# The low halves of the feed-forward weights move from GpSimd to VectorE in a gated attention block

## What was changed

GpSimd's three loops over low halves are taken out. VectorE makes the low half of first-weight tile 2 behind that of tile 1, all eight up low halves in the order chunk 0, then chunk 1, and the eight down low halves in pairs between the splits of the hidden tiles.

```diff
-FIRST_LOW_POOL = [2]
-UP_LOW_POOL, UP_LOW_DVE = [(0, 1), (0, 0), (0, 2), (0, 3), (1, 0)], [(1, 1), (1, 2), (1, 3)]
-DOWN_LOW_POOL, DOWN_LOW_DVE = [0, 1, 2, 3, 4, 5], [6, 7]
...
-            for k in FIRST_LOW_POOL:
-                pool.wait_ge(first_high[k], 1)
-                nc.gpsimd.tensor_tensor(first_split[:, 1, k], first_w[:, k], first_split[:, 0, k].bitcast(FP32),
-                                        ALU.subtract).then_inc(first_low[k], 1)
-            for c, k in UP_LOW_POOL:
...
-            for m in DOWN_LOW_POOL:
...
             first_low_half(1)
+            first_low_half(2)
             head_outputs(2)
...
-            for c, k in UP_LOW_DVE:
-                dve.wait_ge(up_high[c][k], 1)
...
+            for c in range(UP_CHUNKS):
+                for k in range(KT):
+                    dve.wait_ge(up_high[c][k], 1)
+                    nc.vector.tensor_tensor(up_split[:, 1, c, k], up_sb[:, c, k], up_split[:, 0, c, k].bitcast(FP32),
+                                            ALU.subtract).then_inc(up_low[c][k], 1)
             dve.wait_ge(expert_high, 1)
...
+            def down_low_half(m):
+                dve.wait_ge(down_high[m], 1)
+                nc.vector.tensor_tensor(down_split[:, 1, m], down_sb[:, m], down_split[:, 0, m].bitcast(FP32),
+                                        ALU.subtract).then_inc(down_low[m], 1)
+
+            for m in range(2):
+                down_low_half(m)
             split_hidden(0)
+            for m in range(2, 4):
+                down_low_half(m)
             split_hidden(1)
...
             split_hidden(2)
+            for m in range(4, 6):
+                down_low_half(m)
             split_hidden(3)
-            for m in DOWN_LOW_DVE:
...
+            for m in range(6, MT):
+                down_low_half(m)
```

More of the change, by code:

```diff
@@ L311, in _ @@
                                         ALU.add).then_inc(wo_centred, 1)
-            for k in FIRST_LOW_POOL:
-                pool.wait_ge(first_high[k], 1)
-                nc.gpsimd.tensor_tensor(first_split[:, 1, k], first_w[:, k], first_split[:, 0, k].bitcast(FP32),
-                                        ALU.subtract).then_inc(first_low[k], 1)
-            for c, k in UP_LOW_POOL:
-                pool.wait_ge(up_high[c][k], 1)
-                nc.gpsimd.tensor_tensor(up_split[:, 1, c, k], up_sb[:, c, k], up_split[:, 0, c, k].bitcast(FP32),
-                                        ALU.subtract).then_inc(up_low[c][k], 1)
-            for m in DOWN_LOW_POOL:
-                pool.wait_ge(down_high[m], 1)
-                nc.gpsimd.tensor_tensor(down_split[:, 1, m], down_sb[:, m], down_split[:, 0, m].bitcast(FP32),
-                                        ALU.subtract).then_inc(down_low[m], 1)
             pool.wait_ge(var3_ready, 1)
@@ L657, in _ @@
                                         ALU.subtract).then_inc(x2T_low, 1)
-            for c, k in UP_LOW_DVE:
-                dve.wait_ge(up_high[c][k], 1)
-                nc.vector.tensor_tensor(up_split[:, 1, c, k], up_sb[:, c, k], up_split[:, 0, c, k].bitcast(FP32),
-                                        ALU.subtract).then_inc(up_low[c][k], 1)
+            for c in range(UP_CHUNKS):
[3 more added lines that the diff above has]
+                                            ALU.subtract).then_inc(up_low[c][k], 1)
             dve.wait_ge(expert_high, 1)
@@ L695, in _ @@
             split_hidden(2)
+            for m in range(4, 6):
+                down_low_half(m)
             split_hidden(3)
-            for m in DOWN_LOW_DVE:
-                dve.wait_ge(down_high[m], 1)
-                nc.vector.tensor_tensor(down_split[:, 1, m], down_sb[:, m], down_split[:, 0, m].bitcast(FP32),
-                                        ALU.subtract).then_inc(down_low[m], 1)
+            for m in range(6, MT):
+                down_low_half(m)
             dve.wait_ge(x2_full, 1)
```

## What the kernel has to compute

```python
x = x + tanh(g_xattn) * attention(layernorm(x), ctx, ctx)      # 32 query heads, 8 key/value heads
y = layernorm(x)                                               # 128 x 512
logits = y @ gate_w                                            # 512 x 8, the two largest are summed
h = relu(y @ up_w) ** 2                                        # 512 x 1024
shared = h @ down_w                                            # 1024 x 512
moe = ((y @ fc1_w) @ expert_w) * sum(top_k(logits, 2))         # 512 x 256, 256 x 256
x = x + tanh(g_ffn) * (layernorm(shared + moe @ fc2_w) * gamma + beta)
```

## Baseline

| | before |
|---|---|
| time, median of 3 runs | 66.13 us (65.47 to 67.12) |
| profiled execution: span of its slowest core (its time is not recorded apart from this) | 65.0 us |
| spans of the 8 cores in it | 59.0 to 65.0 us |
| VectorE busy | 47.2 us (73%), 101 instructions |
| GpSimd busy | 30.2 us (46%), 36 instructions |
| TensorE matmul busy | 50.1 us (77%) |
| ScalarE busy | 29.2 us (45%) |
| share of the chain of waits: GpSimd | 22%, of it down_split L322 16%, up_split L318 6% |

### Profiler output for the unedited kernel

How to read it: one execution, slowest core, us unless ns; L and a number is a source line. 1 busy time by engine, 2 the same in 40 slices (tenths; PEclk the granted TensorE clock), 3 DMA queues, 4 the chain that set the end, 5 groups by cost and what they waited for, 6 DMA issues and landing times.

```text
span 65.0 us, 1032 instructions; the slowest of 8 cores (59.0 to 65.0 us)
## 1 busy us (share of the span) xinstructions
PE 50.1 (77%) x337; PEld 42.1 (65%) x337; DVE 47.2 (73%) x101; ACT 29.2 (45%) x62; POOL 30.2 (46%) x36
## 2 busy tenths in 40 slices
PE   5999309999998998997958999502957999999000
PEld 3769109999888565565927898202807999999000
DVE  0983400297999969599899999999999462980860
ACT  5201300386757988931999629800541464400000
POOL 5403000007899039890976999999991000000200
PEclk9999995599999999999999999995555558999997
DMA  0599489989999999898994000000000000000004
GB/s 0 202 271 82 119 288 389 199 333 457 392 286 330 295 295 247 187 202 275 298 346 187 13 0 0 0 0 0 0 0 0 0 0 0 0 10 0 0 25 136
DMA packets 3317, 9.52 MB, mean 147 GB/s; under 512 B 496, under 2 KB 752, under 8 KB 3184
## 3 DMA queue, kind: packets, MB, share of 16 engines
q1 hardware_dynamic: 3312, 9.46, 48.1%
HBM read 9.19 MB, written 0.26 MB: 146 GB/s over the span
## 4 chain that ended last, share of the span: by engine, by line
POOL 22%; issue 20%; PE 20%; DVE 19%; DMA 12%; SPq 2%; POOLq 1%; DVEq 1%
POOL down_split L322 16%; DMA wq_sb<-wq 12%; PE o_bank L764 7%; POOL up_split L318 6%; DVE first_split L588 4%; DVE mx L522 4%; PE t_bank L817 3%; PE o_bank L830 3%; DVE first_split L584 2%; PE s_bank L797 2%; DVE q_split L533 2%; PE a_bank L809 2%; PE s_bank L856 1%; SPq L256 1%; DVE qst L576 1%
## 5 line engine op out<-in xcount | busy, mean ns | idle before, releaser
L322 POOL TENSOR_TENSOR down_split<-down_sb,down_split 128x512 fp32r<-128x512 f32 x6 | 10.1, 1721 | 0.0
L318 POOL TENSOR_TENSOR up_split<-up_sb,up_split 128x512 fp32r<-128x512 f32 x5 | 6.9, 1397 | 2.8 <-DVE up_split L580 2.8
L764 PE MATMUL o_bank<-wq_sb,xT 128*128 128x128 f32 x32 | 5.9, 343 | 2.7 <-DMA wq_sb<-wq 2.7
L989 PE MATMUL s_bank<-down_split,qst 128*128 128x256 f32 x48 | 8.0, 320 | 0.0
L989 PEld LDWEIGHTS s_bank<-down_split,qst 128*128 128x128 f32 x48 | 7.3, 226 | 0.0
L960 PE MATMUL t_bank<-up_split,kz 128*128 128x512 f32 x24 | 7.2, 439 | 0.0
L764 PEld LDWEIGHTS o_bank<-wq_sb,xT 128*128 128x128 f32 x32 | 5.2, 248 | 2.9 <-issue 2.9
L300 POOL TENSOR_TENSOR wo_part<-wo_sb 128x512 f32<-128x512 f32 x2 | 2.6, 1276 | 9.0 <-DMA wo_sb<-wo 9.0
L325 POOL TENSOR_TENSOR rstd<-vare,mhalf 128x1 f32<-128x1 f32 x1 | 0.6, 553 | 12.3 <-DVE vare L718 12.3
L310 POOL TENSOR_TENSOR wo_sb<-wo_sb,wo_mean 128x512 f32<-128x512 f32 x4 | 4.2, 1064 | 3.1 <-DVE wo_mean L571 3.1
L522 DVE TENSOR_REDUCE mx<-s_bank 128x4 f32<-128x512 f32 x8 | 5.2, 684 | 0.4 <-PE s_bank L797 0.4
(11 more groups left out here) (130 smaller groups left out, 115.8 us busy)
## 6 DMA issues: line engine op xcount, KB each, us to landing
up_sb<-up SPq DMA_DIRECT2D x4, 512.0 KB, 16.2
down_sb<-down SPq DMA_DIRECT2D x4, 512.0 KB, 22.9
small_sb<-small SPq DMA_DIRECT2D x1, 1296.0 KB, 13.9
wq_sb<-wq SPq DMA_DIRECT2D x4, 256.0 KB, 7.7
wo_sb<-wo SPq DMA_DIRECT2D x2, 512.0 KB, 10.5
keys_sb<-keys SPq DMA_DIRECT2D x2, 256.0 KB, 3.7
affine_sb<-affine SPq DMA_DIRECT2D x1, 512.0 KB, 20.1
x_sb<-x SPq DMA_DIRECT2D x1, 256.0 KB, 3.0
```

The lines of the kernel that those rows point to most:

```text
L318: nc.gpsimd.tensor_tensor(up_split[:, 1, c, k], up_sb[:, c, k], up_split[:, 0, c, k].bitcast(FP32), ALU.subtract).then_inc(up_low[c][k], 1)
L322: nc.gpsimd.tensor_tensor(down_split[:, 1, m], down_sb[:, m], down_split[:, 0, m].bitcast(FP32), ALU.subtract).then_inc(down_low[m], 1)
L764: last = nc.tensor.matmul(q_bank(j), xT[:, k, :], wq_sb[:, j, k, :], start=(k == 0), stop=(k == KT - 1))
L989: last = nc.tensor.matmul(s_bank[n][:, 0:OUT_HALF], h_split(part, slice(m, m + 1))[:, 0, :], down_split[:, w, m, halves[n]], start=(m + pa ...
```

## A guess before measuring

The prediction took VectorE to bound the kernel, with TensorE waiting through it. It summed 5.9 - 1.3 - 1.5 + 1.5, less a little for order, to about 4.8 us gained: 61.3 us, range 59.3 to 63.7.

## Timing with the edit

New time over old: 0.912, so faster.

The changed kernel takes 60.81 us (median of 4, 59.72 to 62.61) against 66.02 us before (65.47 to 67.12); the ratio of the runs that a slower clock on one die did not disturb is 0.912, 95% interval 0.900 to 0.924. Faster, inside the predicted range.

The account below looks back on a forecast made before the run.

Parts of the forecast that it names:

- All low halves on VectorE at 0.65 us, since GpSimd is idle: VectorE's low halves: each priced at 0.65 us with GpSimd idle, against about 1.72 us while GpSimd was subtracting.
- The latent split 3.5 us earlier: VectorE up to the latent split: 4.1 us less, about 0.6 lost as the attention's output projection then ends last.
- The expert product 5.9 us earlier: Where the expert product may start: fc2 subtractions from 2.72 to 1.3, small addition about 1 us less; 5.9 us in all.
- 1.3 us lost to two down low halves before the first hidden split: First two of six further down low halves on VectorE delay the first hidden split by 1.3 us.
- TensorE's pauses between down products against the clock's return: Down products: TensorE pauses some 2 us, a shorter 1.2 GHz stretch returns 1 to 2; summed as - 1.5 + 1.5.
- The clock's term: TensorE's stretch at 1.2 GHz shorter after shorter pauses: gives back 1 to 2 us, entered as 1.5.
- little for order: At the end of the sum: an unsized deduction for order, with the total put at about 4.8 us.
- The rival, that 1.7 us is VectorE's own time, 75 us: VectorE's subtractions: eleven further at 1.72 us, about 6 us hidden, give 75 us; chance of slower 0.03.
- the first terms: Sum's opening terms: 5.9 us gained where the expert product may start, 1.3 lost before the first hidden split.
- the last two: Sum's closing terms, at the down products: 1.5 us lost to TensorE's pauses, 1.5 given back by the clock.

## Looking back

### Why the prediction was right

**Main cause.** The gain comes from GpSimd falling silent. Before, while GpSimd was subtracting, VectorE's instructions with both operands in SBUF waited inside themselves for a GpSimd instruction: 1.76 us instead of 0.68 for a 128x512 subtraction, 1.22 instead of 0.15 us for an addition of 128x1. With GpSimd's twelve subtractions left out of the old kernel altogether, TensorE multiplying by the high halves in their place and VectorE's program untouched, it took 56.1 us instead of 65.9, and VectorE's subtractions 0.69 us each. With eleven of them put back into the new kernel, writing to a tile that nobody reads, it took 70.2 us instead of 60.8. The Trainium skill, page "SBUF — State Buffer", section "Who interferes with whom", has the rule: a VectorE instruction with two SBUF inputs contends with a GpSimd instruction that reads SBUF, not with one that only writes it. The runs agree on both halves: 22 memsets on GpSimd left the subtractions at 0.68 us and the kernel at 60.0 us. The same page, section "SBUF: two separate sides", calls the shared ports "an exclusive lock, not a bandwidth split"; with GpSimd's instructions cut in half VectorE's took 1.22 us, which is its own time plus half the former wait, so the runs agree.

**Step by step.** All lengths are from the end of the attention output projection, in the traces.

- *All low halves on VectorE at 0.65 us, since GpSimd is idle.* Right: eight took 4.89 us, 0.61 for each further one (one instruction lasts 0.68 us, and neighbours overlap a little).
- *The latent split 3.5 us earlier.* It was 4.1 (TensorE's latent transposes at 12.1 and 8.0). The prediction charged 0.35 us for one more first low half here, but that one ran ahead of the projection's end, where it held up nothing, and 5.2 us for the eight up halves.
- *The expert product 5.9 us earlier.* It was 6.6 (16.2 and 9.6): the fc2 halves (2.72 to 1.29) and the small addition (1.22 to 0.15) as predicted, on top of the 0.6 above.
- *1.3 us lost to two down low halves before the first hidden split.* It was 1.0. The first down product stood 0.8 us behind the start of the expert product on the two cores of before that were back at full clock there, and stands 1.8 us behind it after, all cores at full clock. The rest passed under the expert product. (On the other six cores of before it was 1.4, since the expert product itself ran at half clock.)
- *TensorE's pauses between down products against the clock's return.* The sum set them equal at 1.5 us, though its sentence said some 2 for the pauses. The down products took 8.1 us on the same two cores of before and 9.5 on the four cores of after that kept the full clock, so the pauses cost 1.4 us. The clock gave back about 1.0: between the best and the worst core it took 2.1 us before (25.1 and 27.2) and takes 1.1 after (20.9 and 22.0), since it fell again on four of eight cores. The clock's term was the one sized too large, by 0.5 us.
- *Sum.* The terms as written give 5.9 - 1.3 - 1.5 + 1.5 = 4.6 us, and less with its "little for order"; the 4.8 stated does not come out of them. Measured on the worst cores it is 6.6 - 1.0 - 1.4 + 1.0 = 5.2, and 5.2 by the medians as well (5.8 by the ratio 0.912). So the mechanism was right, and the nearness of the figure owes something to errors that cancel: 1.0 us too little in the first terms, 0.4 too much in the last two.
- *The rival, that 1.7 us is VectorE's own time, 75 us.* Ruled out: with GpSimd writing zeros 22 times in place of subtracting, and with its twelve subtractions left out, VectorE's subtraction took 0.68 and 0.69 us. Its price was wrong too: eleven at 1.72 us less 6 us hidden are 12.9 us more, so 79 us and not 75.

**What the chain of waits said.** It gave GpSimd's down and up low halves 22% of the span, as if they came late. The six down halves did not. In the kernel before, the last was ready at 48.98 us and the first down product started at 50.58; on all cores they were 1.0 to 1.6 us early:

```profile
38.84 10.14 POOL L322 TENSOR_TENSOR down_split<-down_sb,down_split 128x512 fp32r<-128x512 f32 x6
```

```profile
50.58 1.48 PE L989 MATMUL s_bank<-down_split,qst 128*128 128x256 f32 x6
```

With only the down halves put back on GpSimd, they were ready 6 us before TensorE wanted them, and the kernel took 65.6 us. Their cost was in VectorE's instructions, which the chain counts as work.

### What to carry to other kernels

Before moving elementwise work to GpSimd to relieve VectorE, look at the length of the same VectorE instruction with GpSimd busy and with it idle; if they differ, the help is charged to the engine that is to be helped. Here six subtractions "for free" on GpSimd cost 4.8 us against making them on VectorE (65.6 and 60.8 us). What GpSimd did here at little cost beside a VectorE on the critical path was work that does not read SBUF (the memsets, 60.0 us, with 0.2 us on a cast); instructions of VectorE that read one operand from PSUM kept their length beside its subtractions (0.42 us); a 128x1 instruction of over 1 us is the quickest sign of the fault.

### What the runs showed of the hardware

- Turns are not always taken. With only the six down low halves put back on GpSimd, six cores alternated (VectorE's eight subtractions 11.4 us), while on two cores VectorE ran them back to back in 4.9 us and one GpSimd subtraction was held for 5.34 us. Those two cores had spans of 59.0 and 58.8 us against 60.9 to 63.0. The program is the same; what decides it stays open.
- Casts from SBUF to SBUF are held too: 1.37 us instead of 0.28 for 128x256 on those two cores, beside GpSimd's subtractions, and 0.65 instead of 0.42 us for 128x512 beside its memsets.
- Both engines pay. With its instructions cut into half tiles a GpSimd subtraction of 128x256 took 1.17 us under VectorE's run and 0.72 at its shortest.
- With a pause of 3.3 to 3.6 us on TensorE the granted clock fell to 0.50 (1.2 GHz), within the pause or behind it, on all eight cores (in the kernel before, and with six down low halves ahead of the first hidden split). In the changed kernel, with pauses of 0.59, 0.88 and 0.67 us, it fell on four of eight, and with the memsets added, with pauses of 0.83, 0.90 and 0.67 us, on one of eight. So these pauses alone do not decide it, and what does stays open.
